# Two-layer graph attention on eight cores: reciprocals, mask strips and value projections moved within the first layer's loop

### What does this kernel compute?

```python
h = relu(layernorm(x))
# layer 0: 4 heads of 64, all 2048 keys; bq, bk, bv, bo, gamma, beta as usual
scores = clip(q @ k.T / sqrt(64), -10, 10)
scores = where(adj == 0, -10, scores)
out = softmax(scores) @ v @ Wo.T + bo + h
x = x + layernorm(out) * gamma + beta
# layer 1
h = relu(layernorm(x));  Wh = h @ W          # per head
e = leaky_relu(ei[:, None] + ej[None, :], 0.2)
att = softmax(where(adj > 0, e, -9e15))
x = x + elu(att @ Wh)
```

### Which lines change?

The reciprocals of a chunk move from group `2n + 5`, between its two clips, to group `2n + 4`, behind the second clip. `r_f` and the semaphore `den_in` become two. Late strips are converted from the ninth group on (group 8), two to four groups later than before, and the loads are moved with them; residual loads move from groups 13, 32, 48, 49 to 15, 32, 50, 51. The first tile's clip bounds are made by GpSimd and not VectorE. The value projections of the last two preparation steps are done in the loop's first two groups. The last chunk's reciprocals are stored from ScalarE's queue, and the second half of the last tile's output projection goes to `psD`, so that it doesn't wait for the first half to be read.

```diff
-PREPARED = 18
-MASK_AT = (5, 9)
+PREPARED = 16
+LATE_V = 2
-READ_AT, INV_AT, NORM_AT, ADD_AT = 3, 5, BEHIND + 1, BEHIND + 2
+READ_AT, INV_AT, NORM_AT, ADD_AT = 3, 4, BEHIND + 1, BEHIND + 2
...
-        r_f = sb("r_f", [P, TW])
+        r_f = sb("r_f", [P, 2, TW])
...
-        LATE_AT = (4, 6, 8, 10, 12) + tuple(range(16, 32, 2)) + tuple(range(34, 50, 2))
-        RESIDUAL_AT = (13, 2 * GPT, 3 * GPT, 3 * GPT + 1)
+        LATE_AT = (8, 10, 12, 14, 16) + tuple(range(18, 34, 2)) + tuple(range(36, 52, 2))
+        RESIDUAL_AT = (15, 2 * GPT, 3 * GPT + 2, 3 * GPT + 3)
-        LOAD_AT = (4, 6, 8) + LATE_AT[4:12] + (2 * GPT,) + LATE_AT[13:20]
+        LOAD_AT = LATE_AT[0:3] + LATE_AT[4:12] + (2 * GPT + 2,) + LATE_AT[13:20]
...
 # SyncE, reciprocals(k)
-                    sp.wait_ge(inv_done, n + 1)
                     if n >= 2:
                         sp.wait_ge(rb_in[n % 2], 32 * (n // 2))
                         sp.wait_ge(norm_done, PAIRS * (n - 1))
-                    sp.dma_start(rd_d[n % 2]..., dr[:, n % 2]).then_inc(inv_out, 16)
+                    if n < T * CH - 1:
+                        sp.wait_ge(inv_done, n + 1)
+                        sp.dma_start(rd_d[n % 2]..., dr[:, n % 2]).then_inc(inv_out, 16)
...
 # GpSimd
+            for i in range(2):
+                pool.wait_ge(adj_in[i], 16)
+                pool.tensor_scalar(mask[:, 8 * i:8 * i + 8, 0:TW], stage[i], 2 * CLIP_RAW, -CLIP_RAW,
+                                   ALU.mult, ALU.add).then_inc(mask_done[i], 1)
...
+                if q == SUMS - 2:
+                    pool.wait_ge(v_done, BLK // 2)
...
 # ScalarE, follow(k)
-                    if n:
-                        act.wait_ge(den_in, 16 * n)
+                    if n >= 2:
+                        act.wait_ge(den_in[n % 2], 16 * (n // 2))
...
+                if k == GROUPS - PAIRS + INV_AT:
+                    n = T * CH - 1
+                    act.wait_ge(inv_done, n + 1)
+                    act.wait_ge(rb_in[n % 2], 32 * (n // 2))
+                    act.wait_ge(inv_out, 16 * n)
+                    act.dma_start(rd_d[n % 2]..., dr[:, n % 2]).then_inc(inv_out, 16)
...
 # VectorE
+                        out = psD if j and t == T - 1 else psO
...
-                for i in range(2):
-                    if v == MASK_AT[i]:
-                        dve.wait_ge(adj_in[i], 16)
-                        dve.tensor_scalar(mask[:, 8 * i:8 * i + 8, 0:TW], stage[i], 2 * CLIP_RAW, -CLIP_RAW,
-                                          ALU.mult, ALU.add).then_inc(mask_done[i], 1)
...
                 if k < GROUPS:
                     clip(2 * k)
-                invert(k)
                 if NORM_AT <= k < GROUPS + NORM_AT:
                     normalize(k - NORM_AT)
                 if k < GROUPS:
                     clip(2 * k + 1)
+                invert(k)
+                if k < LATE_V:
+                    prepare(PREPARED + k)
...
 # TensorE
-                        if j:
+                        if j and t == T - 1:
+                            pe.wait_ge(sums_read, T * CH)
+                        elif j:
                             pe.wait_ge(y_done, 2 * t + j)
...
-            for v in range(PREPARED):
+            for v in range(PREPARED - 1):
                 prepare(v)
...
                 if k < GROUPS:
                     scores(2 * k)
                     scores(2 * k + 1)
+                if k < LATE_V:
+                    prepare(PREPARED - 1 + k)
```

More of the change, by code:

```diff
@@ L265, in layer0 @@
         adj_w, edge_w = mask[:, :, :].bitcast(I32), edge[:, :].bitcast(I32)
-        a_rows = r_f[:, :].rearrange("p (i h d) -> p i h d", i=2, h=H)
+        a_rows = r_f[:, 0].rearrange("p (i h d) -> p i h d", i=2, h=H)
         wa = ctxT[:, :, :].rearrange("p a w -> p (a w)").rearrange("p (c i h d) -> p c i h d", c=FH, i=2, h=H)
@@ L304, in layer0 @@
         sums_read = sem("sums_read")
-        den_in, inv_done, inv_out = sem("den_in"), sem("inv_done"), sem("inv_out")
+        den_in = [sem(f"den_in{i}") for i in range(2)]
+        inv_done, inv_out = sem("inv_done"), sem("inv_out")
         rb_in = [sem(f"rb_in{i}") for i in range(2)]
@@ L425, in reciprocals @@
                         sp.wait_ge(norm_done, PAIRS * (n - 1))
-                    sp.dma_start(rd_d[n % 2].rearrange("h (b q) -> (h b) q", q=TW // 32), dr[:, n % 2]).then_inc(inv_out, 16)
+                    if n < T * CH - 1:
+                        sp.wait_ge(inv_done, n + 1)
+                        sp.dma_start(rd_d[n % 2].rearrange("h (b q) -> (h b) q", q=TW // 32), dr[:, n % 2]).then_inc(inv_out, 16)
                     sp.wait_ge(inv_out, 16 * (n + 1))
@@ L654, in follow @@
                     act.wait_ge(sums_done, n + 1)
-                    if n:
-                        act.wait_ge(den_in, 16 * n)
-                    else:
+                    if n >= 2:
+                        act.wait_ge(den_in[n % 2], 16 * (n // 2))
+                    elif n == 0:
                         act.wait_ge(w_done, 1)
-                    act.activation(r_f[:, :], psD[:, :], ACT.Copy).then_inc(sums_read, 1)
+                    act.activation(r_f[:, n % 2], psD[:, :], ACT.Copy).then_inc(sums_read, 1)
                     act.wait_ge(sums_read, n + 1)
@@ L662, in follow @@
                         act.wait_ge(inv_out, 16 * (n - 1))
-                    act.dma_start(dr[:, n % 2], r_f[0:P:32, :].rearrange("h (b q) -> h b q", q=TW // 32)).then_inc(den_in, 16)
+                    act.dma_start(dr[:, n % 2], r_f[0:P:32, n % 2].rearrange("h (b q) -> h b q", q=TW // 32)).then_inc(den_in[n % 2], 16)
                 t = tile_at(k, RES_AT, RES_L)
@@ L683, in follow @@
                         ins.then_inc(unit_done, 1)
+                if k == GROUPS - PAIRS + INV_AT:
[3 more added lines that the diff above has]
+                    act.wait_ge(inv_out, 16 * n)
+                    act.dma_start(rd_d[n % 2].rearrange("h (b q) -> (h b) q", q=TW // 32), dr[:, n % 2]).then_inc(inv_out, 16)
                 t = inner_at(k, RELU1_AT)
@@ L801, in take_output @@
                         dve.wait_ge(hb_done, t + 1)
-                        dve.tensor_tensor(x1[:, t, 2 * j:2 * j + 2, :], psO.rearrange("p (a f) -> p a f", a=2),
+                        out = psD if j and t == T - 1 else psO
+                        dve.tensor_tensor(x1[:, t, 2 * j:2 * j + 2, :], out.rearrange("p (a f) -> p a f", a=2),
                                           x1[:, t, 2 * j:2 * j + 2, :], ALU.add).then_inc(y_done, 1)
@@ L831, in invert @@
                 if n is not None:
-                    dve.wait_ge(den_in, 16 * (n + 1))
+                    dve.wait_ge(den_in[n % 2], 16 * (n // 2 + 1))
                     dve.reciprocal(dr[:, n % 2], dr[:, n % 2]).then_inc(inv_done, 1)
@@ L1104, in project @@
                             for pair in range(PAIRS):
-                                ins = pe.matmul(psO[:, a * F:(a + 1) * F], ctxT[:, pair, col:col + P],
+                                ins = pe.matmul(out[:, a * F:(a + 1) * F], ctxT[:, pair, col:col + P],
                                                 w_o[:, pair, :], start=pair == 0, stop=pair == PAIRS - 1)
@@ L1143, in second_layer @@
                             pe.wait_ge(y_done, 2 * T)
-                        else:
-                            pe.wait_ge(sums_read, T * CH)
                         pe.wait_ge(ei_done, i + 1)
```

### What does the profiler show before the change?

The page is one execution under the profiler, slowest core; times in us unless marked ns, Lnnn a source line. Parts: engine busy times, 40 slices in busy tenths (PEclk is TensorE's granted clock), DMA queues, the critical chain, the costliest instruction groups (busy, mean ns, idle before and its releaser), DMA issues.

```text
span 576.6 us, 10757 instructions; the slowest of 8 cores (568.3 to 576.6 us)
## 1 busy us (share of the span) xinstructions
PE 534.6 (93%) x4305; PEld 326.2 (57%) x4305; DVE 421.1 (73%) x629; ACT 377.8 (66%) x439; POOL 401.3 (70%) x261
## 2 busy tenths in 40 slices
PE   8999979999999999999999887839898999999993
PEld 7796213222422224222242226738897999999993
DVE  4854946776888877888778735689969979786743
ACT  3563756656757576576745642379969889799611
POOL 0004746977979989699897982062888979978840
PEclk9999989999999999999999999969999999999998
DMA  6983052544444544445412140130102103200022
GB/s 161 301 185 119 25 125 77 130 116 126 112 113 113 148 112 112 113 136 134 103 39 75 39 107 6 19 94 1 39 2 38 27 13 38 38 2 1 1 76 73
DMA packets 44754, 47.40 MB, mean 82 GB/s; under 512 B 12128, under 2 KB 28320, under 8 KB 44704
## 3 DMA queue, kind: packets, MB, share of 16 engines
q1 hardware_dynamic: 40480, 46.44, 31.2%
q10 hardware_dynamic: 4224, 0.26, 0.5%
HBM read 44.04 MB, written 2.39 MB: 81 GB/s over the span
## 4 chain that ended last, share of the span: by engine, by line
PE 67%; DVE 9%; DMA 8%; POOL 7%; issue 3%; ACT 3%; SPq 1%; ACTq 0%; DVEq 0%; POOLq 0%
PE psA L1493 21%; PE psS L1053 17%; PE psN L1067 15%; PE psDO L1086 4%; PE psS L1003 3%; PE psDO L1105 3%; DMA rb<-reciprocals 3%; PE psN L1003 2%; DMA e_sums<-bv 2%; DVE ring_p L1409 2%; DVE ring_s L1404 2%; DMA reciprocals<-dr 2%; DVE e_sb L823 1%; POOL red L1281 1%; DMA xr<-ei_between 1%
## 5 line engine op out<-in xcount | busy, mean ns | idle before, releaser
L1493 PE MATMUL psA<-xy,ring_p 128*128 128x195 bf16 x1024 | 177.1, 250 | 15.5 <-DVE ring_p L1409 10.5
L1493 PE MATMUL psA<-xy,ring_s 128*128 128x195 bf16 x1024 | 177.1, 250 | 0.0
L1053 PE MATMUL psS<-q_sb,k_sb 64*128 64x512 f32 x512 | 129.4, 619 | 5.4 <-DVE e_sb L823 4.8
L1364 ACT ACTIVATE ring_s<-eiB,xr 128x1024 int8<-128x1024 f32 x112 | 118.0, 1132 | 0.0
L1493 PEld LDWEIGHTS psA<-xy,ring_p 128*128 128x128 fp8e4 x1024 | 100.9, 99 | 17.1 <-issue 9.5
L823 DVE SCALAR_TENSOR_TENSOR e_hi<-psS,mask 128x1024 f32<-128x1024 f32 x72 | 87.3, 1217 | 27.6 <-PE psS L1053 27.4
L733 ACT ACTIVATE e_hi<-e_hi 128x1024 f32<-128x1024 f32 x72 | 75.2, 1055 | 47.0 <-DVE e_hi L823 46.7
L1493 PEld LDWEIGHTS psA<-xy,ring_s 128*128 128x128 fp8e4 x1024 | 100.7, 98 | 0.3
L1053 PEld LDWEIGHTS psS<-q_sb,k_sb 64*128 64x128 f32 x512 | 43.4, 186 | 88.9 <-issue 52.1
L733 ACT ACTIVATE e_sb<-e_sb 128x1024 f32<-128x1024 f32 x56 | 58.6, 1054 | 48.2 <-DVE e_sb L823 46.7
L823 DVE SCALAR_TENSOR_TENSOR e_sb<-psS,mask 128x1024 f32<-128x1024 f32 x56 | 67.9, 1218 | 20.3 <-PE psS L1053 20.0
(11 more groups left out here) (166 smaller groups left out, 721.7 us busy)
## 6 DMA issues: line engine op xcount, KB each, us to landing
rb<-reciprocals SPq DMA_DIRECT2D x64, 256.0 KB, 4.1
xr<-adjT SPq DMA_DIRECT2D x24, 512.0 KB, 3.8
eiB<-ei_between SPq DMA_DIRECT2D x7, 512.0 KB, 6.6
wh<-x SPq DMA_DIRECT2D x4, 512.0 KB, 9.5
e_sb<-adjT SPq DMA_DIRECT2D x1, 2048.0 KB, 18.2
x<-adjT SPq DMA_DIRECT2D x1, 2048.0 KB, 22.7
xr<-x SPq DMA_DIRECT2D x4, 512.0 KB, 5.3
out<-o_sb SPq DMA_DIRECT2D x4, 512.0 KB, 3.0
```

What stands on the lines that cost most here:

```text
L1053: ins = pe.matmul(psS[:, s % 2, i, :], k_sb[rows, pair, kb * P:(kb + 1) * P], q_sb[rows, t, pair], start=True, stop=True)
L1364: ins = act.activation(ring_s[:, n % RING, k, :], row, ACT.Sign, bias=ejb[:, KC * c + k, hd:hd + 1])
L1493: ins = pe.matmul(psA[:, i % BANKS, br * PARTS * XW:(br + 1) * PARTS * XW], part[:, n % RING, k, tt * TW + j * P:tt * TW + (j + 1) * P], x ...
```

### What were the times without the change?

| what | value |
|---|---|
| time, median of 3 runs | 582.47 us (578.69 to 636.09) |
| profiled execution, its own time | 578.4 us |
| its span on the slowest core | 576.6 us (568.3 to 576.6 over the cores) |
| busy: PE, DVE, ACT, POOL | 534.6, 421.1, 377.8, 401.3 us |
| chain that ended last, by engine | PE 67%, DVE 9%, DMA 8%, POOL 7% |
| DVE `nrm` L788, idle before it | 18.4 us, of it 17.9 until `rb` landed |
| `rb<-reciprocals`, issue to landing | 4.1 us median, 64 transfers |
| `xr<-adjT` (strips), issue to landing | 3.8 us median, 24 transfers of 512 KB |

### What was expected?

TensorE was taken as the limit in the settled loop, so gains lay at its start: 8 us in sum, 1.5 us taken off, from about 579 us to 572.5 us, range 566 to 580 us.

### Faster or slower?

The edit cost 0.76% of the run time.

The changed kernel is slower, not faster: the ratio of its time to that of the kernel before is 1.0076, with a 95% interval of 1.0046 to 1.0106. On the median of 579.61 us measured beside it for the kernel before, that is about 584 us; the forecast was 572.5 us.

A forecast was written before the change was run, and what follows sets the result against it.

The forecast's parts named there:

- 1.5 us lost: Taken off the gain: group 15's residual load waits for a conversion of group 16 and stands before that group's reciprocals.
- the way to a slower kernel: In the loop, the reciprocal behind the second clip meets an unlanded store of the sums; about 600 us, slower by over 2% 0.07.
- the 2.9 us that one pair of groups left: Slack read in the loop: store of the sums issued at 100.98, second clip, ahead of the moved reciprocal, ends at 103.90.
- its price of 32 us with nothing absorbed: Size put on the slower-kernel case: the store lands 1 us too late in most of the 32 chunks.
- The stall at the first normalization: Loop's start: VectorE stands 5.07 us until the reciprocals' broadcast lands; an earlier store without strips ahead was to gain 5.1 us.
- the slow products after it: Loop's start: 16 numerator products after the stall take 3.43 us against 1.92 later; 1.5 us was to be gained.
- The value products: Last 24, 2.87 us, leave the path before the scores; VectorE takes two additions of about 0.7 us: minus 1 us net.
- The masks on GpSimd: Masks move to GpSimd, said to be idle then; put at 0.
- The half microsecond for the projection and the last store: Projecting the last half into another bank and issuing the last store from ScalarE's queue: 0.5 us gained.

### Why the kernel became slower and the prediction missed

The forecast was 8 us gained at the loop's start and its ends, 1.5 us lost, 572.5 us. The kernel became 0.76% slower (interval 0.46 to 1.06%), about 4.4 us. The loss has two causes: the reciprocals, moved a group earlier, wait for sums whose store the strip loads hold up (28.8 us of waits a core against 3.0, about 2.9 us of time), and the later tables of loads cost about 2.5 us.

**The main cause, and the step that failed.** The prediction named the wait of the early reciprocal for the store of its sums only as the way to a slower kernel, at 7% and 600 us, and put nothing for it in the sum. It set the 2.9 us that one pair of groups left against no landing of that store, and took the strips where they were. In the changed kernel the reciprocal follows the issue of the store by 2.94 us. SyncE now issues a 512 KB strip 1.5 to 2.5 us ahead of about half of these stores (122 of 248) where it was 3.5 to 4 us, since it stores and broadcasts the reciprocals of the same even group first. The last packet of such a store then ends 2.4 to 3.4 us after its issue in the median and up to 5.6 us, not 1.5; with the strip closer still, up to 5.7 us. VectorE stands in its order with the next clip behind it, and TensorE waits for that clip before it makes the next scores. VectorE's waits there rose from 3.0 to 28.8 us a core. With the reciprocals alone put back they fell to 3.4 us and the ratio to 1.0026 (1.0002 to 1.0050), from 1.0076 (1.0046 to 1.0106), about 2.9 us less; with the reciprocals alone moved in the kernel before they rose to 31.2 us, ratio 1.0038 (0.9998 to 1.0078). With the strip loads cut to a sixteenth and the place kept they were 9.5 us. The store is on ScalarE's queue, the strips on SyncE's, and that didn't part them. The Trainium skill's "Trainium Kernel Development and Optimization", under Key Constraints, says that DMAs issued from the Sync, Scalar and GpSimd queues all run on the same 16 DMA engines and interleave; the traces agree, with 1.5 us for the 8 KB alone and up to 5.7 us beside a strip.

The mechanism that the prediction named came, in 18 of 32 chunks, but not at its price of 32 us with nothing absorbed. In the loop of the profiles the reciprocals' waits rose by 25.8 us on the mean core, while VectorE's waits for scores fell from 45.7 to 32.7 us and those for the broadcast from 16.9 to 8.9 us.

**The tables, the second half of the loss.** With the reciprocals put back, the later tables of strips and residual loads still cost: with the old tables as well the kernel was 0.43% faster (ratio 0.9983, 0.9961 to 1.0005), about 2.5 us. So reciprocals and tables share the loss about equally. The intervals of these two single steps overlap slightly; that both together carry the whole loss is clear of them. What in the tables costs is read from traces: with the reciprocals put back, groups 16 to 23 took 38.1 us, and with the old tables 35.7 us. The prediction took off 1.5 us because the load of the fifteenth group waits for a conversion of the sixteenth and stands in front of the reciprocals. In the changed kernel the normalization behind it waited 1.4 us on average, and groups 16 to 23 took 1.46 us longer, so that term had the right size there; with the reciprocals put back the same wait was 2.2 to 4.6 us. No run moved the residual load alone.

**The stall at the first normalization.** It went, with the slow products after it (16 of them take 1.92 us, not 3.43), as forecast. The granted clock in those 3.43 us was 0.55 of full, nearly all of it at the lower of the two levels, shortly after 3.85 us in which TensorE stood idle; in the changed kernel it was 1.00 from 72.0 to 86.5 us. But 5.1 and 1.5 us were read on one core; over the eight the wait was 2.9 to 5.1 us, and group 7 with groups 8 to 15 gained 3.6 us, of which groups 4 to 6 gave back 0.6 through two reciprocals that waited. So 6.6 us forecast became 3.0. And it was the tables that did it: with the reciprocals put back and the new tables kept, groups 4 to 15 took 48.2 us, in the whole change 48.5; with the reciprocals alone moved they took 51.3, before 51.5.

**The value products.** Forecast as 1 us gained, because VectorE was to set the pace (2.87 us less two additions of 0.7 leave 1.5, not 1); on the mean core they cost 0.8. The loop starts 1.25 us earlier, but in TensorE's order each half stands ahead of the next group's scores, and groups 0 to 3 take 2.1 us longer. Over all profiles the five kernels with the products in the loop start it 0.8 us earlier than the three without, and take 13.0 us for groups 0 to 3 against 10.95: a cost of about 1.3 us, the masks on GpSimd included. The time doesn't resolve this.

**Masks and end.** The masks on GpSimd show no price in the time that could be told apart. The half microsecond for the projection and the last store can't be seen: from group 63 to layer 1's first product it took 55.2 us, 54.6 before, and 55.5 to 55.7 in two variants with the old end.

**The slowest core.** The stretches of a mean core add to +1.4 us; the measured 4.4 is that of the slowest of eight. The executions that list their cores say the same. In the seven behind the ratio the mean core took 575.8 us and the slowest 582.1, 12.6 us above the fastest; in 34 of the kernel before, measured later, 575.2 and 579.4, a gap of 8.2 us. With the reciprocals alone moved the mean core was 0.5 us faster than beside it (574.5 against 575.0) and the slowest 2.0 us slower (581.0 against 579.0); the gap was 11.5 us there, 10.3 us with the reciprocals alone put back in the changed kernel, and 7.6 us with the tables put back too. So what the change costs is mostly that the cores part. The waits fall unevenly: with the reciprocals alone moved, 22.2 us on the core with the shortest loop (271.6 us from group 0 to 63) and 47.0 us on the one with the longest (283.2 us). In the changed kernel the slowest core had the most of them, 35.1 us, and 116.8 us in three stretches that took 107.1 on the slowest core before; but the fastest core of that execution had 31.6 us, so the sum of the waits does not order the cores by itself. The forecast priced every term on a single core and had no term for the spread. Why that core loses the most was not tried.

### What carries over to other kernels?

An engine that runs in order should not take an operation earlier than its worst landing: measure the slack in the stretches where bulk loads run, on several cores, not in a quiet one. When the metric is the slowest core, such a wait can cost by its unevenness, even where it leaves the mean core as it was. When a step moves by one slot, see which bulk DMAs it now shares its window with; another queue doesn't keep a small transfer clear of it. A queue that waits for one thing delays everything behind it, so a load whose wait ends later than its slot belongs behind the urgent stores of that slot.

### What did the runs show of the hardware?

In the changed kernel a store of 8 KB (packets of 64 bytes) took 1.5 us (median) to its last packet with no load near it or with a 512 KB load issued on another queue 3 us or more ahead of it, 2.4 us with one 2.5 us ahead, and 4.9 us with one at the same time. The broadcasts on that queue seem to count as well: the 2.4 us are of loads with 512 KB of broadcasts ahead of them, and 28 stores with a load 2.5 us ahead and no broadcast in front of it, in the kernel before and in the two runs with the reciprocals put back, took 1.5 us (1.8 at most). No run took the broadcasts away alone. The Trainium skill's "DMA: Bandwidth & Descriptors", under Queues, rings and completion order, says that each DMA engine goes round between the queues it has work for, a whole packet at a time; late packets of the small queue beside a full large one agree with that, though no run here shows the order of packets within an engine.

The strip loads cost even the kernel before 1.2% (0.9861 to 0.9904 with small ones), and not by the mean core alone, which in the profiles lost 2.8 us to them and over the executions 4.9 us: in the profiles the cores' spans reached from 567.6 to 572.9 us with small loads, and from 568.3 to 576.6 with full ones.
